# Blank rows from ScalarE's queue, positions one slot later, and the key-score mask written by ScalarE

**Profiler page.** The page is one execution under the profiler, slowest core; times in us unless marked ns, Lnnn a source line. Parts: engine busy times, 40 slices in busy tenths (PEclk is TensorE's granted clock), DMA queues, the critical chain, the costliest instruction groups (busy, mean ns, idle before and its releaser), DMA issues. The chain is left out here.

```text
span 786.6 us, 22685 instructions
## 1 busy us (share of the span) xinstructions
PE 682.2 (87%) x9069; PEld 580.2 (74%) x9069; DVE 537.6 (68%) x1475; ACT 352.5 (45%) x738; POOL 347.0 (44%) x354
## 2 busy tenths in 40 slices
PE   4697949989989899899899887349999999999995
PEld 3575737757768667677677565239999999999994
DVE  6847837867977868778768664546757775777562
ACT  3313515435544444444455343046546654665451
POOL 3202103424334445435333353114766676667656
PEclk9958979999999999999999999659999999999998
DMA  7563793875434335346144243375777576667411
GB/s 220 156 153 98 202 184 109 219 171 172 135 130 113 105 131 157 101 131 173 62 126 134 104 137 117 120 228 163 232 206 230 190 235 203 222 196 229 140 47 48
DMA packets 98890, 122.57 MB, mean 156 GB/s; under 512 B 8813, under 2 KB 87752, under 8 KB 98802
## 3 DMA queue, kind: packets, MB, share of 16 engines
q1 hardware_dynamic: 92146, 103.42, 46.6%
q0 software_dynamic: 6656, 17.89, 6.2%
HBM read 64.31 MB, written 28.45 MB: 118 GB/s over the span
## 5 line engine op out<-in xcount | busy, mean ns | idle before, releaser
L815 ACT ACTIVATE p_t<-bank 128x512 f32<-128x512 f32 x128 | 76.1, 596 | 147.8 <-PE bank L650 147.8
L1622 DVE SCALAR_TENSOR_TENSOR h_l<-bank,h_h 128x320 fp32r<-128x320 f32 x128 | 62.3, 487 | 73.2 <-ACT h_h L1583 68.8
L1207 POOL TENSOR_TENSOR parts<-rest,parts 128x512 bf16<-128x512 f32 x32 | 37.2, 1163 | 121.8 <-DVE parts L877 121.8
L1019 DVE TENSOR_REDUCE nmx<-bank 128x4 f32<-128x384 f32 x128 | 67.1, 549 | 22.9 <-PE bank L618 22.5
L1506 PE MATMUL bank<-h_h,w_h 128*128 128x320 f32 x256 | 80.5, 314 | 1.9 <-DVE h_l L1622 0.7
L1506 PE MATMUL bank<-xt_h,w_h 128*128 128x320 f32 x256 | 80.0, 312 | 1.4 <-DVE xt_l L1617 1.4
L1506 PE MATMUL bank<-xt_h,w_l 128*128 128x320 f32 x256 | 79.7, 311 | 0.0
L1506 PE MATMUL bank<-xt_l,w_h 128*128 128x320 f32 x256 | 79.7, 311 | 0.0
L1506 PE MATMUL bank<-h_l,w_h 128*128 128x320 f32 x256 | 79.1, 309 | 0.0
L1506 PE MATMUL bank<-h_h,w_l 128*128 128x320 f32 x256 | 79.1, 309 | 0.0
L1583 ACT ACTIVATE h_h<-bank 128x320 fp32r<-128x320 f32 x128 | 56.0, 437 | 31.0 <-PE bank L1506 31.0
(11 more groups left out here) (239 smaller groups left out, 1899.1 us busy)
## 6 DMA issues: line engine op xcount, KB each, us to landing
q_stack_or_weights<-in_L_ffn_w SPq DMA_DIRECT2D x32, 1024.0 KB, 7.1
q_stack_or_weights<-parts SPq DMA_DIRECT2D x96, 128.0 KB
k_stack<-parts SPq DMA_DIRECT2D x96, 128.0 KB, 2.4
expert_in<-zero SPq DMA_DIRECT2D x10, 1030.0 KB, 12.0
residual<-expert_in SPq DMA_DIRECT2D x16, 259.0 KB
xin<-in_L_attn_x SPq DMA_DIRECT2D x8, 512.0 KB, 3.8
rows<-in_L_attn_x SPq DMA_DIRECT2D x8, 512.0 KB, 3.6
out_rows<-rows SPq DMA_DIRECT2D x8, 512.0 KB, 3.8
```

Source lines behind the costliest of these rows:

```text
L815: nc.scalar.activation(p_t[slot % NPT][:, :], S2[slot % 2][:, :], ACT.Exp).then_inc(exp_ready.sem, 1)
L1019: v.tensor_reduce(nmx[:, :, h], S1[n % 2][:, 0:NT * SEEN].rearrange("p (t j) -> p t j", t=NT), AX_X, ALU.max, negate=True).then_inc(s1_fre ...
L1207: g.tensor_tensor(parts[m][:, 2, :], rest[m % 2][:, :], parts[m][:, 1, :], ALU.subtract).then_inc(p3_ready.sem, 1)
L1622: v.scalar_tensor_tensor(h_l[:, m, :], UP[m % NU][:, 0:CAP], 0.0, h_h[:, m, :].bitcast(F32), ALU.max, ALU.subtract).then_inc(h_split.sem, 1)
```

**Starting point.**

| | before |
|---|---|
| median of 3 runs | 791.26 us (786.43 to 791.28) |
| the profiled execution | 788.35 us, span 786.6 us |
| TensorE busy | 682.2 us (87%) |
| VectorE busy | 537.6 us (68%) |
| ScalarE busy | 352.5 us (45%) |
| GpSimd busy | 347.0 us (44%) |
| issue of one piece of zeros on SyncE's queue (1030 KB), min / median / max | 0.59 / 0.97 / 4.41 us |
| one piece of zeros until it landed, min / median / max | 7.8 / 12.0 / 18.8 us |

**Computes.**

```python
i = jnp.arange(W)[:, None]                    # W = 64
j = jnp.arange(2 * W)[None, :]
base = (j > i) & (j <= i + W)
sc = jnp.einsum('bhnid,bhnjd->bhnij', Qb, Kw) / np.sqrt(D)
sc = jnp.where(mask[None, None], sc, -jnp.inf)
p = jax.nn.softmax(sc, axis=-1)
out = jnp.einsum('bhnij,bhnjd->bhnid', p, Vw)
...
expert_idx = jnp.argmax(probs, axis=-1)
mask = jax.nn.one_hot(expert_idx, E, dtype=jnp.int32)
locations = jnp.cumsum(mask, axis=0) - 1      # the positions
mask = mask * (locations < C)
dispatch = jnp.einsum('tec,td->ecd', sec_mask, tokens)
h = jax.nn.relu(jnp.einsum('ecd,edh->ech', dispatch, w1))
expert_out = jnp.einsum('ech,ehd->ecd', h, w2)
```

**Patch.** Three things change. The zeros are written in twenty pieces of half the size, issued by ScalarE: four in slot 8 of the prologue, eight in each of the steps 0 and 1. The job that counts the positions (D.LOC) moves from the head of slot 14 to the head of slot 15. The mask of the key scores is written into the bank by ScalarE, at the end of the slot in which it took the exponential out of that bank; TensorE's mask matmul stays only for the first two heads of batch 0. The bookkeeping of the ring's order is written anew, with the same meaning.

```diff
-    14: ["D.LOC", "L.LT2", "C.PR2", "C.PR3"],
-    15: ["C.RP"],
+    14: ["L.LT2", "C.PR2", "C.PR3"],
+    15: ["D.LOC", "C.RP"],
...
-            N_ZERO, ZERO_ROWS = 10, SLOTS // P // 10
+            N_ZERO, ZERO_ROWS = 20, SLOTS // P // 20
+            ZERO_AT = (5, 6, 7, 9, 10, 11, 12, 13)
...
# TensorE, scores_k
-                        if not (is0(b) and h < 2):
-                            pe.wait_ge(exp_ready.sem, exp_ready.at(b, h - 1))
                         r = S2[h % 2]
-                        mm(r[:, :], ident_b[:, :], mask_k[:, :, :], start=True, stop=False, skip_group_check=True)
+                        if is0(b) and h < 2:
+                            mm(r[:, :], ident_b[:, :], mask_k[:, :, :], start=True, stop=False, skip_group_check=True)
+                        else:
+                            pe.wait_ge(s2_masked.sem, s2_masked.at(b, h - 1))
...
# ScalarE
+                    def set_mask(h):
+                        nc.scalar.activation(S2[h % 2][:, :], mask_k[:, :, :], ACT.Copy).then_inc(s2_masked.sem, 1)
+
+                    def tail(kind, s, c, slot):
+                        if kind in ("first", "mid", "last") and slot < (H if kind != "last" else H - 2):
+                            act.wait_ge(exp_ready.sem, exp_ready.at(s, slot + 1))
+                            set_mask(slot)
...
# ScalarE, head of a slot
+                        if kind == "pro" and slot == 8:
+                            act.wait_ge(sem("zero_set"), 1)
+                            zero_slots(nc.scalar, range(4))
+                        if kind == "first" or is1(s):
+                            if slot in ZERO_AT:
+                                zero_slots(nc.scalar, [4 + 8 * s + ZERO_AT.index(slot)])
...
# SyncE
-                                if kind == "pro":
-                                    sp.wait_ge(sem("zero_set"), 1)
-                                    zero_slots(sp, range(2))
-                        if slot in (7, 9, 11, 13) and (kind == "first" or is1(s)):
-                            sp.wait_ge(s2_full.sem, s2_full.at(s, slot))
-                            zero_slots(sp, [2 + 4 * s + (slot - 7) // 2])
```

More of the change, by code:

```diff
@@ L77, with runs_in @@
 NORM1 = 5
[L78 to L87, removed]
-def batch_of(name, step):
-    return {"A": step + 1, "C": step, "L": step, "D": step - 1}[name[0]]
+STEPS = [("pro", -1), ("first", 0)] + [("mid", i) for i in range(1, B - 1)] + [("last", B - 1), ("epi", B)]
+BEHIND = {"P": 1, "N": 2, "A": 1, "C": 0, "L": 0, "D": -1}
+def batch_of(name, step):
+    return step + BEHIND[name[0]]
+def runs_in(kind, step, name):
+    if name[0] == "P":
+        return kind == "pro"
+    if name[0] in "CL" and kind in ("pro", "epi"):
+        return False
+    return (1 if name[0] == "N" else 0) <= batch_of(name, step) < B
+JOBS = [(i, name) for k, i in STEPS for slot in range(17) for name in SLOT_JOBS[slot] if runs_in(k, i, name)]
+JOB_AT = {job: n for n, job in enumerate(JOBS)}
 class Job:
@@ L99, in __init__ @@
         self.kind = kind
[L100 to L103, removed]
+        at = JOB_AT[(step, name)]
+        self.bank, self.done = at % SB, at + 1
+        self.before = None
         if at >= SB:
[L105 to L111, removed]
+            i, prev = JOBS[at - SB]
+            self.before = (prev, batch_of(prev, i))
 class Signal:
@@ L179, in adaln_moe_kernel, with zero_slots @@
             slots_zeroed = sem("slots_zeroed")
-            N_ZERO, ZERO_ROWS = 10, SLOTS // P // 10
-            def zero_slots(sp, parts):
+            N_ZERO, ZERO_ROWS = 20, SLOTS // P // 20
+            ZERO_AT = (5, 6, 7, 9, 10, 11, 12, 13)
+            def zero_slots(eng, parts):
                 for i in parts:
@@ L186, in zero_slots @@
                     n = ZERO_ROWS * ROW // ZC
-                    sp.dma_start(block.rearrange("p (n c) -> p n c", n=n),
+                    eng.dma_start(block.rearrange("p (n c) -> p n c", n=n),
                                  zero[:, :].unsqueeze(1).to_broadcast([P, n, ZC])).then_inc(slots_zeroed, 16)
@@ L332, in adaln_moe_kernel @@
             mxp_ready = sig("max_parts_ready", 2)
+            s2_masked = sig("s2_masked", H)
             s2_full, exp_ready, pv_done = sig("s2_full", H), sig("exp_ready", H), sig("pv_done", 4)
@@ L401, in __call__ @@
                         for name in SLOT_JOBS[slot]:
-                            if name not in ORDER[kind]:
+                            if (s, name) not in JOB_AT:
                                 continue
                             stage, what = name.split(".")
-                            b, p = batch_of(name, s), c if stage in "CL" else 1 - c
+                            b, p = batch_of(name, s), c if stage in "CLN" else 1 - c
                             fn = self.jobs.get(what.rstrip("0123456789"))
@@ L829, in _ @@
                     steps(Run(act, {"T": job_T, "Q": job_Q, "K": job_K, "GQ": job_GQ, "V": job_V, "PR": job_PR,
-                                    "RP": job_RP, "OT": job_OT, "H": job_H, "LG": job_LG}, head))
+                                    "RP": job_RP, "OT": job_OT, "H": job_H, "LG": job_LG}, head, tail))
                 @block.vector
```

**Outcome.** Run time went down by 2.6%.

The kernel with the change took 769.52 us (median of 4 runs, 769.4 to 772.5) against 791.21 us for the kernel before beside it: a ratio of 0.9738 with a 95% interval of 0.9707 to 0.9769, 21.7 us less. On a second chip, beside 796.99 us for the kernel before, it took 773.13 us, a ratio of 0.9716 (0.9676 to 0.9755). The two executions that were profiled took 788.35 us before and 769.4 us after, 19.0 us apart, so lengths read from the two traces add up to less than the difference of the medians.

What follows compares the result with a forecast made beforehand. The prediction took TensorE to set the pace in the middle steps (busy 53.77 of 59.00 us). It summed 18 (mask) + 6 (zeros and positions) - 3 (issues) = 21 us gained, so 770 us, range 759 to 784.

Steps and rivals of the forecast that it cites:

- 18 for the mask: Key scores: 126 mask matmuls of 0.22 us leave TensorE, bound 27.7 us; 18 us counted as gained.
- 6 for the two other parts: Zeros and positions: 6 us together, from most of the 6.2 us maxima wait and part of the 5.7 us bank waits.
- 0.22 us of TensorE freed per head: Mask matmul ahead of a head's key scores holds TensorE from 291.78 to 292.00; 126 x 0.22 = 27.7 us bound.
- a third of it taken back: Middle steps: VectorE, at 47 of some 56 us, should by its waits take back a third of the mask's gain.
- the next limit: Middle steps: VectorE's chains, 46.98 us busy, or ScalarE's new work hold up the step once TensorE is relieved.
- The stretch of 59.00 us: Between 177 and 236 us, taken as a middle step: TensorE busy 53.77, VectorE 46.98, ScalarE 29.08 us.
- ScalarE has a slot to spare: ScalarE's mask copy ends slot h and is wanted in slot h+2; few direct waits expected, 9.4 us of copies a step.
- the single 6.2 us wait for the maxima: TensorE once waited 6.2 us for maxima sharing the blank rows' queue; moving the rows should mostly remove it.
- The charge for the issues: Twenty issues of zeros on ScalarE, sixteen in steps 0 and 1, charged at 3 us.
- the slow case: ScalarE, steps 0 and 1: sixteen issues of 4.4 us cost 70, half reaching TensorE: 802 us; slower by over 1%: 0.07.
- the 5.7 us of waits seen: TensorE's waits for the bank of the positions; moving positions a slot later should free part of them.

**Why the time came out as forecast, and which steps were wrong.**

**The main cause.** No one part carries the 21.7 us; it is the sum of three gains and of smaller losses in the prologue and the last step. Measured alone against the kernel before on the same chip, the zeros in twenty pieces on ScalarE's queue gave 11.5 us (785.53 against 796.99), the mask on ScalarE 11.2 us (786.55 against 797.73) and the later positions 4.4 us (793.33 against 797.73); the full change on the second chip gave 23.9 us (773.13 against 796.99). Zeros and positions together, with the mask left on TensorE, gave 19.2 us (778.54 against 797.73), so most of the gain came from the parts that the forecast had counted least. The traces show where it lies. From the start of step 2 to the last slot of step 6 (a step takes one batch through the pipeline) the kernel before took 268.0 us, 267.7 with the zeros alone moved, 256.3 with the positions alone, 255.6 with both and 247.4 with all three: some 12 us from the positions and 8 us from the mask. What the zeros give lies in steps 0 and 1, and most of what the positions give is lost again in the last step. The forecast of 770 us counted 18 for the mask, 6 for the two other parts and 3 as a charge, and hit 769.5 because errors in the terms cancelled: that is luck.

**The mask: the mechanism was right, the term too large.** The forecast had 0.22 us of TensorE freed per head and a third of it taken back. The 0.22 us is there (0.50 us down to 0.28 us between the matmuls around it), but half came back: per middle step 3.5 us were freed and the step fell by 1.7 to 1.8 us, because TensorE's waits grew from 6.3 to 11.3 us in three steps. With the matmul put back on top of ScalarE's mask, the step returned from 49.8 to 51.6 us. The forecast named VectorE as the next limit; most of the new waits are for GpSimd, which itself waited for VectorE in these steps (25.9 us for one tile alone), so which of the two sets the pace is open. The mask alone was worth 11.2 us, not 18. The stretch of 59.00 us that the forecast took for a step is also longer than one (54.0 us), which changed little in its sum.

**ScalarE has a slot to spare: right.** With the mask written by both engines, ScalarE's extra 23.4 us in three steps left the stretch at 154.56 us against 154.55. In the full change TensorE waited for such a copy in two places, 1.3 us in all.

**The zeros: the wait that was named was the wrong one, and the gain too small.** The forecast took the single 6.2 us wait for the maxima, shared 6 us between zeros and positions, and charged 3 us for issues. The zeros alone brought 11.5 us. With them on ScalarE's queue steps 0 and 1 took 108.3 us instead of 126.0 (one chip, positions late in both), with a mean granted clock of TensorE of 0.92 and 1.00 instead of 0.82 and 0.89. The wait for the maxima is still 3.4 us in the full change, and it was 0.5 us in a kernel with the zeros on SyncE's queue. What fell is the sum of TensorE's stops without a recorded releaser: 13.2 to 14.1 us in three kernels with the zeros on SyncE's queue, 1.9 to 7.4 us in four with them on ScalarE's, on the same two chips. In the two traces from the first chip they are 5.1 us before and 4.9 us after, so they do not explain the 21.7 us there. The Trainium skill, "DMA: Bandwidth & Descriptors", section "Issuing engines are not separate DMA queues", says that issuing from several engines saves only the sequencer's time to start a transfer, as all share the same 16 engines. The trace agrees that the queues do not run apart: with the zeros on ScalarE's queue TensorE waits 8.5 us instead of 1.8 for the fill of the key stack, which SyncE's queue brings. Whether the 14.8 us between the two kernels (793.33 and 778.54) contradict the other half, that only issue time is saved, is open, since piece size, start times and order changed with the queue, and twenty pieces on SyncE's queue were not run.

**The charge for the issues: near in size by chance, wrong in place.** An issue held ScalarE for 0.54 us (1.8 at most), not the 4.4 us that the slow case feared. The loss that shows is in the prologue, which the forecast left out: it ended 4.0 us later (60.2 against 56.2 us, and 60.8 against 56.8 us on one chip with only the zeros changed), as the zeros now flow while the key stack is filled.

**The positions: the gain in the middle steps and the loss in the last one were both missed.** The forecast allowed at most the 5.7 us of waits seen, 0.95 us a step. The middle step fell by 2.4 us. The rest fits the 64 value matmuls in the last slot of a step, beside which GpSimd no longer scatters the routed rows: they hold TensorE for 1.0 us instead of 2.7. With the scatter alone held back in the kernel before, ScalarE's wait for them fell from 2.90 to 0.97 us; but the step stayed at 54.1 us, as TensorE then waited for GpSimd, and the kernel as a whole was 1.2% slower. So the cause of the shorter matmuls is shown, and that they make the step shorter is argued from the sum. And the last step, which the forecast did not look at, grew from 38.6 to 47.1 us: the kernel drains GpSimd there behind the scatter, TensorE waits 5.0 us for it, and the granted clock falls to a mean of 0.89. Behind a stretch in which TensorE was busy 1.27 of 6.30 us it was 0.55 for the next 5.70 us. The Trainium skill, "TensorE: Matmul & The Clock Gate", section "What's actually happening", says that the default state is throttled and activity releases it; the trace agrees, at 1.00 in the same step before, where TensorE did not wait so long.

**What to carry to other kernels.**

A freed engine pays only until the next waits: read them for the stretch. Here, with VectorE busy 79% of a step before the change, half of the freed time came back and not a third. A job moved in a pipeline also moves what it triggers; look at what the transfer behind it runs beside, and at the last step, where a drain makes it visible. The wait that the profile showed for a moved job priced the move too low here (0.95 us seen, 2.4 us gained), and the total came out right with wrong terms: run each part alone, and profile the kernel before on the same chip.

**What the hardware showed that was not expected.**

The same 64 value matmuls held TensorE for 2.7 us while GpSimd's indirect scatter ran beside them and for 1.1 us with the scatter held back; why a scatter slows TensorE is not shown. While the zeros flow, TensorE makes stops of up to 4.7 us for which the profile names no releaser, in kernels with the zeros on either queue. Of 24 such stops of over 1.2 us in nine traces, 20 end 1.3 to 1.6 us after a packet of 16384 bytes of the profile's kind "instruction" landed, so TensorE seems to have waited for its instructions. In the middle steps, without zeros, no such stop is seen. What makes these packets late was not tried.
